# Attention logits in 64x64 tiles, eight sets a batch element, in a fused embedding, attention and attention-projection kernel

### What does this kernel compute?

```python
h = concat([patches(x) @ W_tok.T + b_tok, txt], axis=1)      # 32 x 164 x 256
h = h + causal_attention(layernorm(h), W_Q, W_K, W_V)
n = layernorm(h)
q, k, v = split(n @ W_qkv)                                   # 16 heads of 16
sim = mean over heads of cosine(q[5:], g)
sim = (sim - min(sim)) / (max(sim) - min(sim))               # over all tokens of all batch elements
pos = sim > 0.9
# registers are the first 5 tokens; each mask also keeps their keys
x_pos, x_neg = softmax attention with keys of pos, of not pos
out = x_pos for tokens of pos, x_neg for the others, the mean of both for registers
h = h + out @ W_proj + b_proj
```

### What was edited?

The stack of queries and keys now has 51 rows a head in place of 128: three parts of 16 rows, two rows for the classes and one for the maxima, with a row between that holds ones. Eight heads use partitions 0 to 63 and eight use 64 to 127. Each logit matmul is cut to 64 query (or key) columns, so that it takes one half of the rows and one half of the columns of the array. A set holds two heads of one half: two units of 128 rows and one unit with the remaining rows of both, three units side by side in one bank. There are 8 sets in place of 12 groups, and the maxima and exponentials take three units in one instruction. The first phase stores queries and keys three times over in the order of the stack, and the values go to DRAM with a one behind each head's 16 values and are loaded for each batch element. The order of the other work between the sets is new.

```diff
-KPAD = 192
+GH = H // 2
+ROWS_A, ROWS_B = 50, 51
+CLASS_ROW, SHIFT_ROW = 48, 50
 TWO_ONES = (1 + 15 * 2.0 ** -13) * 2.0 ** -7
-SHIFT_ROW = 127
+VP = 288
+NSETS = 8
+BURSTS = ((0,), (1,), (2,), (3,), (4,), (5,), (6,), (7,))
...
+def values_out(nc, act, va, vta, scratch, p, first, tails, done, before, stored):
+    j = p % 2
+    main = va[:, j, :, 0:17 * H].rearrange("p b (h c) -> p b h c", c=17)
+    nc.scalar.activation(main[:, :, :, 0:DH], first.rearrange("p (b h d) -> p b h d", b=2, h=H), ACT.Copy,
+                         scale=1 / UP).then_inc(done, 1)
+    for b in range(2):
+        src = tails[GAP * b:GAP * b + TAIL, 0:D].rearrange("p (g e d) -> p g e d", e=2, d=DH)
+        for e in range(2):
+            dst = vta[GAP * e:GAP * e + TAIL, j, b, 0:17 * H].rearrange("p (g e c) -> p g e c", e=2, c=17)
+            nc.scalar.activation(dst[:, :, e, 0:DH], src[:, :, e, :], ACT.Copy, scale=1 / UP).then_inc(done, 1)
+    act.wait_ge(done, VOUT * (before + 1))
+    for i, t in enumerate((va, vta)):
+        act.dma_start(scratch["v"][2 * p:2 * p + 2, :, i * VP:i * VP + VP].rearrange("b p x -> p b x"), t[:, j, :, :]).then_inc(stored[j], 16)
...
                 def store_q(n, k, half):
                     sp.wait_ge(s["q_dup"], 2 * n + 2)
                     for c in range(KC):
-                        dst = scratch["q"][c * 8:c * 8 + 8, :, :, :, :].rearrange("h d i b t -> (h d) i (b t)")
-                        sp.dma_start(dst[:, :, bass.ds(n * 2 * TQ, 2 * TQ)],
-                                     qhl[k][:, :, c, :, :].rearrange("p i b t -> p i (b t)")).then_inc(st_q[k], 16)
+                        for j, i in enumerate((0, 1, 0)):
+                            dst = scratch["q"][c, bass.ds(n * 2, 2), DH * j:DH * j + DH, :, :].rearrange("b d s t -> (d s) b t")
...
+        mx = [sb(f"mx{j}", [P, 3 * NSETS]) for j in range(2)]
+        mh = [sb(f"mh{j}", [P, 3 * NSETS], F16) for j in range(2)]
+        mr = [sb(f"mr{j}", [3 * NSETS, P], F16) for j in range(2)]
+        em = sb("em", [P, NSETS, 3 * TQ])
+        vm = [sb(f"vm{j}", [P, 2 * VP]) for j in range(4)]
...
+                def load_rows(n, k, rows):
+                    for c in range(KC):
+                        for t, m in ((qs, "q"), (ks, "k")):
+                            sp.dma_start(t[k][64 * c:64 * c + rows, :], scratch[m][c, bass.ds(n, 1), 0:rows, :, :].rearrange("b r s t -> (b r) (s t)")).then_inc(ld_stack[k], 16)
...
-                def logits(pD, group, n, k, rows, shifted):
-                    for h, at, slot in tiles(group):
-                        if shifted:
-                            lhs = ks[k][:, h, P:KPAD] if group[0] else ks[k][:, h, 0:P]
-                            rhs = q_head(k, P, h, 0, TQ)
-                        else:
-                            lhs = q_head(k, rows, h, P, GAP) if group[0] else q_head(k, rows, h, 0, P)
-                            rhs = ks[k][0:rows, h, 0:T]
-                        w = TQ if shifted else T
-                        m = GAP if group[0] else P
-                        mm = pe.matmul(pD[at:at + m, slot * w:(slot + 1) * w], lhs, rhs, start=True, stop=True)
...
+                def waits_a(i, n, k, half):
+                    if i == 0:
+                        pe.wait_ge(ld_stack[k], half * 64 + 64)
+                        if isinstance(n, int) and n < HEAD:
+                            pe.wait_ge(ld_head[n], 96)
+                    need(pe, s["a_max"], NG * n + i - 1)
+                    pe.sem_inc(s["pe_turn"], 1)
+                def waits_b(i, n, k, half):
+                    if i == 0:
+                        pe.wait_ge(ld_shift[k], half * 64 + 64)
+                        if isinstance(n, int) and n == 0:
+                            pe.wait_ge(s["b_clear"], 4)
+                    need(pe, s["e_ready"], NG * n + i - 1)
+                    pe.sem_inc(s["pe_turn"], 1)
+                def logits(stack, i, k, u):
+                    first, rows, bank, left, lw, right, rw = (
+                        (i ^ 1, ROWS_A, pA, qs, TQ, ks, T) if stack == "a" else (i, ROWS_B, pB, ks, T, qs, TQ))
+                    c, g, at = first % 2, first // 2, 64 * (first % 2)
+                    for m in range(2):
+                        slot = 2 * g + (m if u == 2 else u)
+                        c0, w = (P, lw - P) if u == 2 else (GAP * m, GAP)
+                        mm = pe.matmul(bank[c][GAP * m:GAP * m + w, u * rw:(u + 1) * rw], left[k][at:at + rows, slot * lw + c0:slot * lw + c0 + w],
+                                       right[k][at:at + rows, slot * rw:(slot + 1) * rw], start=True, stop=True, skip_group_check=True)
                     return mm
-                def a_group(i):
+                def both_sets(i):
                     def emit(n, k, half):
-                        if i == 0:
-                            pe.wait_ge(ld_stack[k], half * 112 + 112)
-                            if isinstance(n, int) and n == 2:
-                                pe.wait_ge(ld_set, 64)
-                                pe.wait_ge(s["set_up"], SETUP)
-                                pe.wait_ge(s["dve_set_up"], DVE_SETUP)
-                        need(pe, s["a_max"], NG * n + i - 1)
-                        logits(pA[i % 2], GROUPS[i], n, k, SHIFT_ROW, False).then_inc(s["a_done"], 1)
+                        older = two_before(n, half, k)
+                        has_b = not isinstance(n, int) or n >= 2
+                        if has_b:
+                            waits_b(i, older[0], older[2], older[1])
+                        waits_a(i, n, k, half)
+                        for u in range(3):
+                            if has_b:
+                                mb = logits("b", i, older[2], u)
+                            ma = logits("a", i, k, u)
+                            if u == 2:
+                                if has_b:
+                                    mb.then_inc(s["b_done"], 1)
+                                ma.then_inc(s["a_done"], 1)
                     return emit
-                def b_group(i):
...
+                def pv_group(a, turn):
                     def emit(n, k, half):
+                        if turn == 0:
+                            pe.wait_ge(ld_val[k], half * 16 + 16)
+                        if turn % 2 == 0:
+                            need(pe, s["os_ready"], 2 * n - 1 + turn // 2)
+                        pe.wait_ge(s["e_ready"], NG * n + 4 * (turn // 2) + 3 + turn % 2)
+                        for part in range(2):
+                            for q in range(4):
+                                h = 4 * a + q
+                                g, u = (h % GH) // 2, h % 2
+                                e0 = (2 if part else u) * TQ
+                                mm = pe.matmul(pO[32 * q:32 * q + 32, turn // 2, (turn % 2) * TQ:(turn % 2 + 1) * TQ],
+                                               vm[k][:, part * VP + 17 * h:part * VP + 17 * h + 32], em[:, 2 * g + h // GH, e0:e0 + TQ],
+                                               start=(part == 0), stop=(part == 1), skip_group_check=True)
...
                 def c2(n, k, half):
                     pe.wait_ge(s["on_ready"], 2 * n + 2)
-                    for c in range(KC):
-                        pe.transpose(pX[:, 0, c * TQ:c * TQ + P], on[:, 0, c * P:(c + 1) * P], ident)
-                        mm = pe.transpose(pX[:, 0, c * TQ + P:(c + 1) * TQ], on[0:QTAIL, 1, c * P:(c + 1) * P], ident[0:QTAIL, 0:QTAIL])
+                    for i, c0 in ((1, P), (0, 0)):
+                        for c in range(KC):
+                            mm = pe.transpose(pX[:, 0, c * TQ + c0:c * TQ + c0 + P], on[:, i, c * P:(c + 1) * P], ident)
                     mm.then_inc(s["c2_done"], 1)
-                def late_v(i):
...
-                between = {0: [(3, B, pv_group(3))], 1: [(1, B, max_rows)], 2: [(3, B, c1_first)], 3: [(3, B, c1_tail)],
-                           4: [(2, B, pv_group(0))], 6: [(2, B, pv_group(1))], 7: [(3, B, c2)],
-                           9: [(3, B, project(0)), (2, B, pv_group(2))], 10: [(3, B, project(1))], 11: [(3, B, project(2))]}
-                for i in range(3 * VSTEP):
-                    between.setdefault(i + 1, []).append((0, 2, late_v(i)))
-                run_steps(pe, [stage for i in range(NG) for stage in [(2, B, b_group(i)), (0, B, a_group(i))] + between.get(i, [])],
-                          0, *LOOP, NSTEP, 4)
+                between = {0: [(4, B, project(2)), (3, B, pv_group(1, 2))], 1: [(3, B, pv_group(3, 3)), (1, B, max_rows)],
+                           2: [(3, B, c1_first), (3, B, c1_tail)], 4: [(2, B, pv_group(0, 0)), (3, B, c2)], 5: [(2, B, pv_group(2, 1))],
+                           6: [(3, B, project(0))], 7: [(3, B, project(1))]}
+                for i in range(VSTEP):
+                    for part in range(3):
+                        between.setdefault((3 * i + part) * NG // (3 * VSTEP), []).append((0, 2, late_v(i, part)))
+                stages = []
```

(106 more changed lines are left out.)

213 lines of the change are left out of this document (99 added, 114 removed).

### What did one profiled run look like?

The page is one execution under the profiler, slowest core; times in us unless marked ns, Lnnn a source line. Parts: engine busy times, 40 slices in busy tenths (PEclk is TensorE's granted clock), DMA queues, the critical chain, the costliest instruction groups (busy, mean ns, idle before and its releaser), DMA issues.

```text
span 707.5 us, 21709 instructions
## 1 busy us (share of the span) xinstructions
PE 652.2 (92%) x7393; PEld 458.2 (65%) x7393; DVE 450.0 (64%) x1269; ACT 380.3 (54%) x1049; POOL 92.9 (13%) x169
## 2 busy tenths in 40 slices
PE   5788999999999987778999999999999999999995
PEld 4666776677667754556666666666666666666653
DVE  0467687887788654274667666676767767676621
ACT  0143455555555552322766666766667666676661
POOL 2101121211122101330101110011100111011110
PEclk9999999999999998999999999999999999999997
DMA  7721223333232252597457363564746646366100
GB/s 229 237 84 47 88 85 97 103 110 99 83 106 91 81 148 90 107 203 122 61 64 100 64 99 54 90 97 61 98 56 84 94 64 97 55 87 92 27 20 20
DMA packets 129596, 65.32 MB, mean 92 GB/s; under 512 B 81552, under 2 KB 127248, under 8 KB 129552
## 3 DMA queue, kind: packets, MB, share of 16 engines
q1 hardware_dynamic: 125328, 62.05, 44.3%
q10 hardware_dynamic: 4224, 2.69, 2.0%
HBM read 40.98 MB, written 23.55 MB: 91 GB/s over the span
## 4 chain that ended last, share of the span: by engine, by line
PE 50%; ACT 2%; DMA 2%; DVE 2%; issue 1%; SPq 0%; ACTq 0%; DVEq 0%
PE pB L1007 11%; PE pO L1042 8%; PE pA L1007 7%; PE pX L971 7%; PE pO L1046 5%; PE pX L1066 3%; PE pX L1073 2%; PE pX L1080 2%; PE pX L1081 2%; ACT et L1181 1%; PE pO L971 1%; PE pB L971 1%; DMA em<-sim_parts 1%; DMA class_rows<-cls 1%; PE pX L1055 1%
## 5 line engine op out<-in xcount | busy, mean ns | idle before, releaser
L1244 DVE TENSOR_REDUCE mx<-pA 128x2 f32<-128x328 f32 x384 | 186.3, 496 | 89.4 <-PE pA L1007 79.4
L1181 ACT ACTIVATE em<-pB 128x338 f32<-128x338 f32 x256 | 115.2, 451 | 56.4 <-PE pB L1007 52.8
L1007 PE MATMUL pB<-qs,ks 128*128 128x169 f16 (+1 forms) x1024 | 124.5, 245 | 2.1 <-ACT vta L1120 0.6
L1007 PE MATMUL pA<-ks,qs 127*128 127x164 f16 (+1 forms) x1024 | 119.1, 234 | 3.2 <-DMA ks<-class_rows 2.8
L1007 PEld LDWEIGHTS pB<-qs,ks 128*128 128x128 f16 (+1 forms) x1024 | 53.6, 102 | 62.5 <-issue 25.7
L1181 ACT ACTIVATE et<-pB 128x338 f32<-128x338 f32 x128 | 56.9, 445 | 33.3 <-PE pB L1007 33.3
L1007 PEld LDWEIGHTS pA<-ks,qs 127*128 127x128 f16 (+1 forms) x1024 | 70.0, 105 | 5.5 <-issue 3.6
L1042 PE MATMUL pO<-em,vm 128*32 128x169 f32 x1024 | 63.3, 319 | 3.7 <-ACT et L1181 3.1
L378 PE MATMUL pP<-x2t,wqk 128*128 128x328 f16 x384 | 62.0, 314 | 4.4 <-DVE qhl L612 2.3
L874 POOL TENSOR_TENSOR hb<-h,bp 128x512 f32<-128x512 f32 x16 | 20.8, 1299 | 342.8 <-DVE ot L1291 309.8
L1046 PE MATMUL pO<-et,vt 128*32 128x169 f32 x1024 | 60.4, 307 | 0.0
(11 more groups left out here) (174 smaller groups left out, 1088.4 us busy)
## 6 DMA issues: line engine op xcount, KB each, us to landing
qs<-q_split SPq DMA_DIRECT2D x64, 169.0 KB
q_split<-qhl SPq DMA_DIRECT2D x32, 169.0 KB, 2.6
x_split<-x2t SPq DMA_DIRECT2D x16, 328.0 KB, 3.9
k_split<-khl SPq DMA_DIRECT2D x32, 164.0 KB, 2.4
ks<-k_split SPq DMA_DIRECT2D x32, 164.0 KB
ks<-k_split SPq DMA_DIRECT2D x64, 82.0 KB
out<-ot SPq DMA_DIRECT2D x16, 256.0 KB
xi<-xt SPq DMA_DIRECT2D x9, 384.0 KB, 5.7
```

What stands on the lines that cost most here:

```text
L1007: mm = pe.matmul(pD[at:at + m, slot * w:(slot + 1) * w], lhs, rhs, start=True, stop=True)
L1181: nc.scalar.activation(dst, pB[i % 2][:, 0:2 * TQ], ACT.Exp).then_inc(s["e_ready"], 1)
L1244: dve.tensor_reduce(mx[k % 2][:, c0:c0 + 2], pA[i % 2][:, 0:2 * T].rearrange("p (a t) -> p a t", t=T), AX_X, ALU.max).then_inc(s["a_max"], 1)
```

### How fast was the old version?

| | |
|---|---|
| time, median of 3 runs | 710.7 us (710.46 to 711.79) |
| the profiled execution | span 707.5 us |
| TensorE busy, matmul | 652.2 us (92%) |
| VectorE busy | 450.0 us (64%) |
| ScalarE busy | 380.3 us (54%) |
| 400 to 600 us: TensorE, VectorE, ScalarE busy | 198.53, 137.21, 131.87 us of 200 |
| 290 to 310 us and 310 to 330 us: TensorE busy | 11.63 and 16.59 us of 20 |
| the same stretches: share of the transfer engines | 0.94 and 1.04 |
| transfer packets | 129596, of them 81552 under 512 B |

### What happened to the run time?

Run time went up by 5.2%.

The changed kernel takes 747.8 us (median of 5 runs, 745.7 to 753.4) against 710.5 us before (709.2 to 711.8): 1.052 times as long, 95% interval 1.049 to 1.055. The forecast was 703 us, with 680 to 727 as its range. The profiled execution is the longest of the five (753.4 us), so the losses read from its trace add up to 44.1 us of span where the medians differ by 37.4.

A forecast was written before the change was run, and what follows sets the result against it. TensorE's program was taken to set the pace (busy 198.53 of 200 us). About 1.8 us idle against 1.6 saved a batch left the loop nearly even, changeover and end gave 5 to 10 us: 703 us, range 680 to 727.

The forecast's parts named there:

- the crowded changeover between phases and the end should give 5 to 10 us: Between the phases and at the end: few, long stack loads save 5 to 10 us, less a little for more stores.
- the forecast's own term, the stores: Phase one: more numerous stores take a little off the 5 to 10 us gained at changeover and end.
- Sets of 0.42 us, 3.4 us a batch element, 1.6 us saved with the transposes.: Logits on TensorE: eight sets of 0.42 us replace about 4.7 us a batch, saving 1.3; transposes add perhaps 0.3.
- The normalization steps behind the fourth maximum leave TensorE idle for 1.0 us.: Main loop: maximum, reciprocals and products take 2.1 us, TensorE covers 1.1, so 1.0 us a batch is idle.
- The projection 0.9 us every second batch element, the first transposes 0.4.: Main loop waits: projection for a maximum and register addition, 0.9 us; first transposes behind the attention copy, perhaps 0.4.
- The main loop nearly even, plus or minus 15 us.: Main loop: new idle time and savings on TensorE about cancel, leaving its time nearly even, plus or minus 15 us.
- The forecast's own 1.8 against 1.6: Main loop, per batch: about 1.8 us of returning latency on TensorE against 1.6 us saved by sets and transposes.
- The strongest way to be slower: tiles overlapping in pairs, a set at 0.55 us, 728 us.: Logit sets: tiles overlap only in pairs, a set takes 0.55 us, same waits, 728 us; slower overall given 0.38.

### Why was the prediction wrong?

The main cause of the 37.4 us is work that the change puts ahead of its loop, above all the way of the values through DRAM. The first copy of maxima in the loop came at 366.0 us in place of 333.2: 32.8 of the 44.1 us by which the profiled execution is longer. The loop lost 14.4 and the end gave 3.1 back. With the values kept on chip and everything else as changed, the kernel took 726.3 us, 21.5 less. Two more parts of the change cost there: spreading the class rows over the stacks in DRAM (737.0 us without it, 10.8 less) and regrouping the weights before the first queries (738.7 us without it, 9.1 less). The loop could not pay this back, because what the tiles freed on TensorE went into waits: with the normalization moved ahead of the fourth maximum and nothing else, the kernel took 709.0 us.

- *The step that failed: "the crowded changeover between phases and the end should give 5 to 10 us".* In place of this gain the start of the loop and the end together lost 29.7 us: the loop began 32.8 us later. The forecast counted the loads of the stacks, which did become few and long, and only "a little" for more stores in phase one. Beyond that it put three things in the change at nothing: the values stored and loaded again (ScalarE waited 27.9 us for these stores around the change of phases), and two that stand in lines left out of the diff above, the class rows copied over all stacks and the weights split in small pieces (VectorE 4.72 us in place of 1.22, plus 2.89 us of waiting for ScalarE). Of the forecast's own term, the stores, the run that stored each part once opened phase two 8.5 us sooner: not a little either (as a whole it took 765.5 us, for its four more loads a batch element slowed the loop). Only the end went as said, 3.1 us shorter.
- *Sets of 0.42 us, 3.4 us a batch element, 1.6 us saved with the transposes.* Right in kind, too careful in size. A set took 0.34 us, all four tiles at once, and TensorE's busy time fell by 2.15 us a batch element (11.02 to 8.87 us, over 16 steps of the loop).
- *The normalization steps behind the fourth maximum leave TensorE idle for 1.0 us.* Right: 20.8 us in 17 waits, 1.2 each. Moving them one place earlier removed the wait, and the loop went from 11.45 to 10.37 us a batch element. This is the strongest single lever measured here, but it is a cost that the forecast held, so it does not explain the miss.
- *The projection 0.9 us every second batch element, the first transposes 0.4.* Right: 8.0 us in 9 waits, and 6.7 us in 14.
- *The main loop nearly even, plus or minus 15 us.* The loop lost 14.4 us from its first to its last copy of maxima, at the edge. In the steady part the idle time grew by 2.49 us a batch element where 1.8 were forecast, and the saving was 2.15 against 1.6: 0.34 us lost a step. The first two steps lost 5.6 us more, at a lower granted clock (0.74 against 1.00 from 360 to 400 us); with the class rows loaded for each batch element these two steps took 20.2 us in place of 25.4, so those rows have a part in it. The forecast's own 1.8 against 1.6 would have been 6 us over 32 batch elements, which its 703 us leave out.
- *The strongest way to be slower: tiles overlapping in pairs, a set at 0.55 us, 728 us.* It did not happen. (The sum is off as well: 0.13 us more in each of eight sets is 33 us over 32 batch elements, which on 703 gives 736.) The kernel became slower in a place that the forecast had on its credit side.

What stays open: the parts do not add up. Values, classes and weights give 41.4 us one by one, and with the normalization 80.2, against a loss of 37.4; values, classes and the third store undone together gave 20.2 us, no more than the values alone. The tiles' saving on TensorE stands against these costs, but no run undid all of them at once, so what the tiles by themselves are worth is not shown. Nor is it shown whether the values cost so much because two buffers take turns or because the transfer engines are crowded there. The run without the third store slowed the loop to 11.99 us through late rows of maxima, and why its four extra loads had that effect was not settled.

### What carries over to other kernels?

When a change rebuilds the inner loop, list what it moves to the stretch ahead of the loop, and price each store there with the wait of whoever reuses its buffer: here ScalarE waited 27.9 us for stores out of two buffers that took turns. When an engine that was the limit gets faster, the order of the programs can become the limit; look for its next instruction that needs another engine, and for what stands in front of it there. Here one place in VectorE's order was worth 38.8 us, as much as the whole change lost.

### What did the runs show of the hardware?

Four 64x64 tiles, each on its own half of the rows and of the columns, start within 0.01 us and run side by side: twelve matmuls of 164 or 169 columns pass in 0.34 us, and in 0.24 us where a second set follows at once (507.00 to 507.24 us). The Trainium skill, TensorEngine Tiling (Array Packing), section Tiling Modes, lists 64x64 as four independent tiles; the trace agrees.

Writing the weights in a regrouped order was slow on two engines. ScalarE took 4.79 us for two regrouped pieces of 512 columns and 1.06 us for the same 1024 columns in their own order, in one instruction. VectorE took 4.72 us for eight regrouped pieces of 128 columns and 1.22 us in one instruction; how much of this is the order and how much the number of instructions was not separated.

In the changed kernel no matmul ran from 57.4 to 61.6 us, and from 61 to 68 us the granted clock of TensorE was 0.52. The same 403 matmuls up to the first similarity store took 63.9 us of busy time at a mean clock of 0.92 and 59.7 us at 0.98 in the run without the regrouping.
